# Who forms z for the query projection, and where the query weights are split

## What was changed

VectorE forms z of all 16 tiles, in the order of the halves, and signals each half; ScalarE's eight activations for tiles 8 to 15 are gone, and with them the small operand `shift`. ScalarE writes the high part of the query weights ahead of its copy of v unit 8 (`Z_FROM // 2`) where it was unit 4.

```diff
@@ VectorE
-            dve.scalar_tensor_tensor(shift[:], mv[:, T:TILES, 0], -1.0, rstd[:, 1, T:TILES],
-                                     ALU.mult, ALU.mult).then_inc(shift_ready, 1)
-            for m in range(T):
-                last = dve.tensor_scalar(z[:, m], hall[:, m], mv[:, m, 0:1], rstd[:, 1, m:m + 1],
-                                         ALU.subtract, ALU.mult)
-            last.then_inc(z_ready[0], 1)
+            for s in range(HALVES):
+                for m in range(s * T, (s + 1) * T):
+                    last = dve.tensor_scalar(z[:, m], hall[:, m], mv[:, m, 0:1], rstd[:, 1, m:m + 1],
+                                             ALU.subtract, ALU.mult)
+                last.then_inc(z_ready[s], 1)
@@ ScalarE
             for n in range(VU):
-                if n == 4:
-                    act.wait_ge(shift_ready, 1)
-                    for m in range(T, TILES):
-                        last = act.activation(z[:, m], hall[:, m], ACT.Identity, bias=shift[:, m - T:m - T + 1],
-                                              scale=rstd[:, 1, m:m + 1])
-                    last.then_inc(z_ready[1], 1)
+                if n == Z_FROM // 2:
                     act.wait_ge(wq_in, 16)
                     weight_high(WQ, 0)
```

More of the change, by code:

```diff
@@ L847, in cross_block @@
         tmp = home("ci_tmp", "tq", [P, TILES], F32, small + 2048)
-        shift = home("ci_shift", "tq", [P, T], F32, small + 2560)
         share = home("ci_share", "tq", [P, P], F32, small + 2592)
@@ L866, in cross_block @@
         z_ready = [sem(f"ci_z_ready{s}") for s in range(HALVES)]
-        shift_ready = sem("ci_shift_ready")
         rstd_ready = sem("ci_rstd_ready")
```

## The computation

```python
x = x + attn(layernorm(x))                 # fast weights, ahead of the change
h = layernorm(x)                           # z: (x - mean) / sqrt(var + eps), 16 tiles of 128x256
qh = split_heads(h @ Wq)                   # 256 -> 8 heads x 128
kh, vh = split_heads(ctx @ Wk), split_heads(ctx @ Wv)   # 192 -> 8 x 128
attn = softmax(1.5 * scale * qh @ kh.T)    # rows of 2048 keys, 8 heads
x = x + (attn @ vh) @ Wout + bout
x = x + moe(layernorm(x))                  # 8 experts, behind the change
```

## Baseline

| | |
|---|---|
| median of 3 runs | 1412.86 us (1411.82 to 1415.68) |
| profiled execution, its own time | 1415.48 us |
| its span | 1413.8 us |
| mean granted TensorE clock | 0.982 of full |
| PE busy | 1330.0 us (94%) |
| DVE busy | 1116.2 us (79%) |
| ACT busy | 901.6 us (64%) |
| POOL busy | 885.3 us (63%) |

### Profiler output for the unedited kernel

The page is one execution under the profiler, slowest core; times in us unless marked ns, Lnnn a source line. Parts: engine busy times, 40 slices in busy tenths (PEclk is TensorE's granted clock), DMA queues, the critical chain, the costliest instruction groups (busy, mean ns, idle before and its releaser), DMA issues.

```text
span 1413.8 us, 20498 instructions
## 1 busy us (share of the span) xinstructions
PE 1330.0 (94%) x7244; PEld 1090.7 (77%) x7244; DVE 1116.2 (79%) x1711; ACT 901.6 (64%) x1325; POOL 885.3 (63%) x535
## 2 busy tenths in 40 slices
PE   5999999988999899999999999999999999994998
PEld 4788887876788677777777777777777777773997
DVE  6799998947712779989898988989898998985454
ACT  4544434124655587877777777877778777676674
POOL 2201012124331199998999989989989989874453
PEclk9999999999999999999999999999999999997999
DMA  7502023124565588887888878878878878786572
GB/s 225 80 3 68 1 67 90 33 59 168 201 197 212 161 230 210 208 208 196 211 209 192 220 188 204 219 189 211 206 194 213 211 175 211 178 223 242 180 249 77
DMA packets 171970, 241.22 MB, mean 171 GB/s; under 512 B 34035, under 2 KB 77429, under 8 KB 171872
## 3 DMA queue, kind: packets, MB, share of 16 engines
q1 hardware_dynamic: 156720, 210.21, 58.2%
q10 hardware_dynamic: 13104, 23.86, 5.0%
q0 software_dynamic: 2048, 5.90, 1.1%
HBM read 64.79 MB, written 41.32 MB: 75 GB/s over the span
## 4 chain that ended last, share of the span: by engine, by line
PE 51%; DVE 15%; ACT 5%; issue 4%; DMA 1%; POOL 0%; SPq 0%; ACTq 0%; DVEq 0%; POOLq 0%
PE xa_S L1486 20%; PE xa_O L1503 12%; DVE xa_mxp L1279 5%; PE xa_Y L1440 5%; PE xa_Y L1515 4%; PE ex_H L1938 3%; PE ex_Y L1950 3%; ACT xa_probs L1659 3%; PE xa_O L1440 3%; DVE xa_tq L1292 3%; DVE xa_mx_nb_rinv L1277 2%; DVE hall L1313 2%; DVE xa_mx_nb_rinv L1282 1%; DMA xa_moved<-xa_tq 0%; DVE xa_mx_nb_rinv L1308 0%
## 5 line engine op out<-in xcount | busy, mean ns | idle before, releaser
L1162 POOL TENSOR_TENSOR xa_pT<-xa_moved,xa_pT 128x1024 fp32r<-128x1024 f32 x246 | 586.2, 2406 | 35.8 <-ACT xa_pT L1653 32.6
L1486 PE MATMUL xa_S<-xa_kT,xa_qT 128*128 128x512 f32 x1536 | 397.6, 408 | 14.7 <-ACT xa_probs L1659 11.0
L1659 ACT ACTIVATE xa_probs<-xa_S,xa_mx_nb_rinv 128x1024 f32<-128x1024 f32 x256 | 286.2, 1118 | 174.7 <-DVE xa_mx_nb_rinv L1282 174.6
L1503 PE MATMUL xa_O<-xa_pT,xa_v 128*128 128x512 f32 x1536 | 376.2, 394 | 2.6 <-DVE xa_pT L1335 2.6
L1486 PEld LDWEIGHTS xa_S<-xa_kT,xa_qT 128*128 128x128 f32 x1536 | 286.1, 190 | 102.6 <-ACT xa_probs L1659 41.4
L1503 PEld LDWEIGHTS xa_O<-xa_pT,xa_v 128*128 128x128 f32 x1536 | 289.0, 188 | 68.7 <-DVE xa_pT L1335 2.9
L1292 DVE STREAM_TRANSPOSE xa_tq<-xa_probs 128x1024 f32<-128x1024 f32 x256 | 316.8, 1238 | 13.7 <-ACT xa_probs L1659 6.0
L1653 ACT ACTIVATE xa_pT<-xa_moved 128x1024 fp32r<-128x1024 f32 x254 | 254.1, 1050 | 3.9 <-DMA xa_moved<-xa_tq 3.7
L1277 DVE TENSOR_REDUCE xa_mx_nb_rinv<-xa_S 128x1 f32<-128x1024 f32 x128 | 155.6, 1216 | 80.0 <-PE xa_S L1486 77.7
L1279 DVE TENSOR_REDUCE xa_mxp<-xa_S 128x1 f32<-128x1024 f32 x128 | 157.5, 1231 | 17.8 <-PE xa_S L1486 17.8
L473 PE MATMUL fw_pp<-fw_hT,fw_wqk 128*128 128x512 f32 x384 | 97.9, 405 | 7.4 <-DVE fw_hT L612 4.5
(11 more groups left out here) (228 smaller groups left out, 1811.0 us busy)
## 6 DMA issues: line engine op xcount, KB each, us to landing
xa_moved<-xa_tq SPq DMA_DIRECT2D x508, 256.0 KB, 4.5
heads_k<-ci_outs SPq DMA_DIRECT2D x32, 256.0 KB, 2.0
heads_v<-ci_outs SPq DMA_DIRECT2D x32, 256.0 KB, 2.3
heads_q<-ci_outs SPq DMA_DIRECT2D x32, 256.0 KB, 2.2
xa_chunk<-heads_v ACTq DMA_DIRECT2D x32, 256.0 KB, 3.7
ex_w1s<-in_L_ffn_w_dram SPq DMA_DIRECT2D x8, 1024.0 KB, 7.0
ex_w2s<-in_L_ffn_w_dram SPq DMA_DIRECT2D x8, 1024.0 KB, 9.5
xa_chunk<-heads_q ACTq DMA_DIRECT2D x31, 256.0 KB, 3.5
```

Of the source, the lines that this page charges most:

```text
L1162: pool.tensor_tensor(quadrants(pT[LO], r), unit_moved(r), quadrants(pT[HI], r).bitcast(F32), ALU.subtract).then_inc(lo_ready, 1)
L1486: last = pe.matmul(S[:, k], qT[a][:, i // GT % 2, q], kT[b][h % 2][:, k * 512:(k + 1) * 512], start=(n == 0), stop=(n == 2))
L1503: last = pe.matmul(O[:], v[a][:, j * P:(j + 1) * P], pT[b][:, r % PRING, k], start=(j == 0 and n == 0), stop=(j == JT - 1 and n == 2))
L1659: act.activation(probs[:, unit % RING], S[:, 2 * u:2 * u + 2].rearrange("p a b -> p (a b)"), ACT.Exp, bias=nb[:, s % 2:s % 2 + 1], scale=S ...
```

## Measured

The kernel needs nearly the same time, 0.44% less.

The kernel with the change takes 1407.57 us (median of 9 runs, 1405.49 to 1410.07), the kernel before, in 9 runs beside it, 1413.82 us (1410.57 to 1415.83). The ratio is 0.9956, with a 95% interval from 0.9944 to 0.9969: 6.2 us less by the medians, 4.4 to 7.9 us by the interval. The prediction was 1407.5 us.

What follows compares the result with a forecast made beforehand. The prediction took TensorE to pace the v projection, stalled by ScalarE's one long pause. Idle time 3.9 us plus slow clock 1.5 us made 5.4 us; 1412.86 - 5.4 = 1407.5 us, range 1405 to 1410.5.

Steps and rivals of the forecast that it cites:

- What paces the stretch: v projection: TensorE sets the pace, one unit every 1.13 us; ScalarE copies for 0.60 us and idles 0.53.
- The idle time: v projection, unit 7: TensorE idles 3.51 us; the unit began at 389.18 instead of about 385.3, a loss of 3.9 us.
- The clock: v projection behind the idle time: slow matmuls take about 1.5 us more, three units in 4.9 us where 3.4 is normal.
- The pause that is left: ScalarE between copies 7 and 8: only the split; copy 8 ends at 2.9 us, TensorE waits 0 to 0.2 us.
- z on VectorE: VectorE's eight further tiles cost 2.7 us; z is whole at about 384.7, far ahead of the first transpose at 401.12.
- GpSimd's low part of the query weights: On GpSimd: starts about as late as before and is due only at the q projection, 30 us on.
- Whether the attention keeps the gain: After the q projection: TensorE stays busy to the first score slots, so the 5.4 us gain should reach the attention.
- the strongest rival: Attention's start, where TensorE waits 6.5 us on exponentials, is paced by something unmoved and takes 5.4 us back: 1413 us.

## Looking back

### Why the prediction was right

The main cause: before, ScalarE formed eight tiles of z (4.0 us) and split the query weights (1.9 us) in one piece between two of its copies out of PSUM. TensorE works in units there, each filling one PSUM bank in 1.13 us, and three banks form a ring: unit n waits until ScalarE has copied unit n-3 out. The ring let TensorE run on for about 2.4 us of the pause; then it idled 3.5 us, and its clock was low behind it. With z on VectorE the pause is 1.9 us, and TensorE does not stop. From the first matmul of the v projection to the first of the q projection the kernel before took 45.62 and 45.63 us in two traces, the changed one 40.21 us: 5.4 us less.

- **What paces the stretch.** Said: TensorE does, at 1.13 us a unit, with ScalarE idle 0.53 us in each. Right. With ScalarE given one tile of z per unit, 4 us more in all than after the change, the stretch took 40.22 us and TensorE stayed busy for 40.00 of 40.00 us.
- **The idle time.** Said: unit 7 of the v projection, the first that waits, begins 3.9 us late. Right but for 0.2 us: by starts of matmuls it is 3.7 us (389.18, against 384.38 + 1.13 = 385.51). The 3.9 sets the start of a matmul against the time at which the unit's weight load would have started, 0.2 us ahead of its matmul. The idle time is the pause less about 2.4 us at two lengths: 5.9 us gave 3.5, and 4.0 gave 1.7 (with z left on ScalarE and the split moved away). A pause of 1.9 us gave none, at unit 8 and at unit 4 alike.
- **The clock.** Said: 1.5 us on top. Too small by 0.2 us, from the same mixture: the delay grew from 3.7 us at unit 7 to 5.4 us at unit 10 (394.32, against 385.51 + 3 x 1.13 = 388.90), 1.7 us. The two misses cancel in the sum of 5.4 us. Behind the 3.5 us of idle time the granted clock was 0.62 (389.2 to 391.1 us), then 0.53 (391.1 to 393.2), and three 512-column matmuls took 1.28 us from start to start (391.11 to 392.39), 427 ns each, where five take 1.13 us otherwise, 226 ns each: the lower of the two levels, 1.2 GHz against 2.4. The Trainium skill's page "TensorE: Matmul & The Clock Gate", section "Wait — 56ns, not 53.3ns?", has 426.7 ns and 215.7 ns from start to start for 512 columns at the two levels; the trace agrees on the first and has 226 ns for the second. Behind an idle time of 1.71 us the clock stayed at 1.00, and that kernel lost 2.0 us in the stretch, close to the idle time alone. So cutting the pause from 5.9 to 4.0 us brought 3.4 us for 1.9.
- **The pause that is left.** Said: with the split alone between the copies of units 7 and 8, copy 8 ends 2.9 us behind the start of copy 7, unit 11 wants the bank at 2.97, so it waits 0 to 0.2 us. Right that it does not wait, with more room than said: copy 7 began at 383.26, the next at 385.56, 2.3 us on, and unit 11 began on its beat at 386.46, 3.2 us behind copy 7. The 2.97 was again the start of a weight load.
- **z on VectorE.** Said: 2.7 us more work there, whole far ahead of its first reader. Right: 16 tiles took 5.3 us (375.6 to 380.9), where eight took 2.7, and the last began 11.7 us ahead of the first transpose. VectorE had nothing else to do there.
- **GpSimd's low part of the query weights.** Said: starts about as late as before. Right: 11.2 us behind the first v matmul before (388.72), 11.9 after (385.74).
- **Whether the attention keeps the gain.** Said: yes; the strongest rival was that the attention's start, paced by something that does not move earlier, takes the 5.4 us back (1413 us). Right. From the first q matmul to the first exponential both kernels take 28.6 us (423.10 to 451.7, and 414.10 to 442.7). From the first q matmul to the end of the span it is 990.7 and 990.9 us in the two traces of the kernel before and 990.0 us in that of the change, so nothing was taken back.

That the measured median, 1407.57 us, falls within 0.1 us of the forecast is luck. The kernel before came out at 1413.82 us and not at the 1412.86 us from which the forecast was taken, and the medians differ by 6.2 us and not by 5.4; the two nearly cancel.

What was blurred is the measurement and not the mechanism. The interval of the difference, 4.4 to 7.9 us, holds the 5.4 us of the traces. Twelve more runs of the kernel before gave 1412.41 us, and a kernel with z on VectorE and the split at its old place, run beside them, took 4.9 us less. The first pair of traces differs by 9.7 us in span, of which 3.6 us lie ahead of the changed code, behind one GpSimd product of 7.5 us. The unchanged kernel, profiled again, had it at 2.9 us and a span of 1410.4 us. Of its 6.3 us to the changed kernel, 5.4 lie in the v projection. The other 0.9 lie behind it and do not follow the change: from the first q matmul to the end the six traces have 989.8 to 991.0 us, and one with z on VectorE has the 991.0.

The other half of the change, the split four units further on, brought nothing here: with the split back at unit 4 and z on VectorE the kernel took 1407.48 us. It would have brought most of the gain alone, with z left on ScalarE (1408.91 us), because it breaks the long pause in two.

### What to carry to other kernels

Where an engine empties a ring of PSUM banks and does other work in between, look at the longest single piece of that other work and not at its sum: the ring covers some length of pause, here about 2.4 us with three banks of 1.13 us a unit, and what lies above it is TensorE's idle time. Read as the time of all banks, 3.4 us, less 1.0 us for a copy (0.6 us) and its hand-over, this gives an estimate for another ring; no run varied the banks or the time of a unit. Break the piece up, or give it to an engine that is idle; both brought the same 5.4 us. Before a difference of two spans is explained, compare them landmark by landmark, because one may hold a delay far from the change that another execution does not have.

### What the runs showed of the hardware

- A stall can cost half as much again as its own length. An idle time of TensorE of 3.5 us was followed by a low granted clock, in both traces of the kernel before, and the delay grew from 3.7 to 5.4 us; an idle time of 1.7 us, in one trace, was not followed by it. The idle time of 4.1 us behind the slow GpSimd product was: TensorE ran at a granted clock of 0.50 from 292.2 to 297.5 us. In the v projection the clock still stood at 1.00 while TensorE idled, and fell only after it had resumed, at 389.7 us of the first trace, 0.5 us behind the first matmul.
- One product of GpSimd of 128x1024 fp32 with two inputs in SBUF took 7.5 us in one trace and 2.9 to 3.1 us in five others, with VectorE doing products of the same kind at the time. In the one trace VectorE's six took 6.9 us, in the others 10.4 us, two of them 3.0 us each where 1.2 is usual: what GpSimd lost there, VectorE did not. GpSimd's slow product ended 1.8 us behind the last of VectorE's six, and one with VectorE idle took 1.9 us, so it looks as if it had waited for all six. The Trainium skill's page "GPSIMD Engine Reference", section "Specifications", has GpSimd's SBUF interfaces shared with VectorE, with contention where VectorE has two inputs in SBUF; the traces fit that, and which engine gives way differed from one execution to another.
